# LSTM step of a graph and sequence kernel: ScalarE reads one PSUM cell per gate and half, and the two halves of h are passed on separately

## The diff under test

Each gate and half has its own PSUM cell of one column; the eight cells lie in seven banks, and the eighth bank holds the projection of x. TensorE accumulates w_lo times the first part of h, w_hi times the first part, and w_hi times the second part, all into that one cell, so that a step has 48 matmuls in place of 36 and nothing is left to reduce. The input row goes through no matmul: it stays float32 in xp, and ScalarE reads the cell with the row's column as its bias, one half at a time, in eight activations. tanh(f*c + i*g) is one activation for each half, with sigmoid(i) as its scale and f*c (kept) as its bias; VectorE computes the new c beside it. Each half of h has its own semaphores, and the tiles that a step writes exist twice. The loop over 128 steps of a block is unrolled, with the chunks of the projection between the steps; GpSimd copies the rows of h into the history once a block. The diff, cut to its core:

```diff
+            xp = [sb(f"xp{r}", [P, P, GATES], ctx=st) for r in range(2)]
+            h_rows = [sb(f"h_rows{r}", [P, P, KD], ctx=st) for r in range(2)]
+            h_parts = [sb(f"h_parts{q}", [P, KD, 2], F16, ctx=st) for q in range(2)]
+            sig_f = [sb(f"sig_f{q}", [P, KD], ctx=st) for q in range(2)]
+            tan_g = [sb(f"tan_g{q}", [P, KD], ctx=st) for q in range(2)]
+            sig_i = [sb(f"sig_i{q}", [P, KD], ctx=st) for q in range(2)]
+            sig_o = [sb(f"sig_o{q}", [P, KD], ctx=st) for q in range(2)]
+            tan_c = [sb(f"tan_c{q}", [P, KD], ctx=st) for q in range(2)]
+            kept = [sb(f"kept{q}", [P, KD], ctx=st) for q in range(2)]
+            cell = sb("cell", [P, KD], ctx=st)
...
+            GF, GG, GI, GO = range(4)
+            GATE_BANK = {(GF, 0): 0, (GG, 0): 1, (GI, 0): 2, (GF, 1): 3, (GO, 0): 4, (GI, 1): 5, (GG, 1): 6, (GO, 1): 0}
+            bP = pb[7]
+
+            def cellcol(n, h):
+                return pb[GATE_BANK[n, h]][:, 0:1]
...
+                        begin(b, r)
+                        for u in range(P):
+                            step(b, u, r)
+                            aside(i * 2 + (r + 1), 1 - r, u)
+                begin(NB - 1, 0)
+                for u in range(LAST):
+                    step(NB - 1, u, 0)
...
-                    e.wait_ge(l5_scaled, 1)
-
-                    def step(t, u, r):
-                        e.wait_ge(summed[0], t + 1)
-                        s.activation(sig_f[:, :], gate_in[:, 0, :], ACT.Sigmoid, scale=1 / W_SCALE).then_inc(f_ready, 1)
-                        e.wait_ge(summed[1], t + 1)
-                        s.activation(scan_add[:, :, 0], gate_in[:, 1, :], ACT.Tanh, scale=1 / W_SCALE)
-                        e.wait_ge(summed[2], t + 1)
-                        s.activation(scan_by[:, :, 1], gate_in[:, 2, :], ACT.Sigmoid, scale=1 / W_SCALE).then_inc(scan_ready, 1)
-                        e.wait_ge(summed[3], t + 2)
-                        s.activation(sig_o[:, :], gate_in[:, 3, :], ACT.Sigmoid, scale=1 / W_SCALE)
-                        e.wait_ge(cell, t + 1)
-                        s.activation(tan_c[:, :], scan_out[:, :, 1], ACT.Tanh).then_inc(tanh_cell, 1)
-
+                    e.wait_ge(l5_bias, 1)
+
+                    def step(b, u, r):
+                        q = u % 2
+                        done = e.snap(b * (2 * P) + (2 * u + 2))
+
+                        def squash(to, n, h, func):
+                            e.wait_ge(gates[n][h], done)
+                            return s.activation(to[q][:, h:h + 1], cellcol(n, h), func, scale=1 / W_SCALE,
+                                                bias=xp[r][:, u, n * KD + h:n * KD + h + 1])
+
+                        def tanh_of_cell(h):
+                            e.wait_ge(c_ready[h], done)
+                            s.activation(tan_c[q][:, h:h + 1], tan_g[q][:, h:h + 1], ACT.Tanh, scale=sig_i[q][:, h:h + 1],
+                                         bias=kept[q][:, h:h + 1]).then_inc(tanh_cell[h], 1)
+
+                        squash(sig_f, GF, 0, ACT.Sigmoid).then_inc(f_ready[0], 1)
+                        squash(tan_g, GG, 0, ACT.Tanh)
+                        squash(sig_i, GI, 0, ACT.Sigmoid).then_inc(c_ready[0], 1)
+                        squash(sig_f, GF, 1, ACT.Sigmoid).then_inc(f_ready[1], 1)
+                        squash(sig_o, GO, 0, ACT.Sigmoid)
+                        tanh_of_cell(0)
+                        squash(sig_i, GI, 1, ACT.Sigmoid)
+                        squash(tan_g, GG, 1, ACT.Tanh).then_inc(c_ready[1], 1)
+                        squash(sig_o, GO, 1, ACT.Sigmoid).then_inc(o_seen, 1)
+                        tanh_of_cell(1)
...
+                    def project(b, r, n):
                         e.wait_ge(l5_proj, chunks(b, n + 1))
+                        s.activation(xp[r][:, :, n], bP[:, 0:P], ACT.Identity, bias=bias[:, n:n + 1]).then_inc(l5_xp, 1)
...
+                    def keep(b, r, n):
+                        stand(e, l5_rows, b * P + n)
+                        g.tensor_copy(hist[:, bass.ds(b * P, n), :], h_rows[r][:, 0:n, :]).then_inc(l5_hist, 1)
...
+                    def step(b, u, r):
+                        q = u % 2
+                        turn = e.snap(b * P + (u + 1))
+
+                        def pair(n, k, h):
+                            m(cellcol(n, h), w_lo[:, k, n * KD + h, :], h_parts[q][:, k, 0:1], start=k == 0, stop=False, skip_group_check=True)
+                            m(cellcol(n, h), w_hi[:, k, n * KD + h, :], h_parts[q][:, k, 0:1], start=False, stop=False, skip_group_check=True)
+
+                        def last(n, k, h):
+                            m(cellcol(n, h), w_hi[:, k, n * KD + h, :], h_parts[q][:, k, 1:2], start=False, stop=k == KD - 1,
+                              skip_group_check=True).then_inc(gates[n][h], 1)
+
+                        e.wait_ge(h_first[0], turn)
+                        for n, h in ((GG, 0), (GI, 0), (GF, 1)):
+                            pair(n, 0, h)
+                        e.wait_ge(o_seen, turn)
+                        pair(GF, 0, 0)
+                        e.wait_ge(h_second[0], turn)
+                        for n, h in ((GF, 0), (GG, 0), (GI, 0), (GF, 1)):
+                            last(n, 0, h)
+                        e.wait_ge(h_first[1], turn)
+                        for n, h in ((GF, 0), (GG, 0), (GI, 0), (GF, 1)):
+                            pair(n, 1, h)
+                        e.wait_ge(h_second[1], turn)
+                        for n, h in ((GF, 0), (GG, 0), (GI, 0), (GF, 1)):
+                            last(n, 1, h)
+                        for n, h in ((GO, 0), (GI, 1), (GG, 1), (GO, 1)):
+                            if (n, h) == (GO, 1):
+                                e.wait_ge(f_ready[0], turn)
+                            pair(n, 0, h)
+                            pair(n, 1, h)
+                            last(n, 0, h)
+                            last(n, 1, h)
...
+                    def project(b, n, k):
...
+                        ins = m(bP[:, 0:P], wih[:, k, n, :], xnT[:, k * P:(k + 1) * P], start=k == 0, stop=k == KD - 1)
+                        if k == KD - 1:
+                            ins.then_inc(l5_proj, 1)
+
+                    def aside(b, r, u):
...
+                        elif u == AT_X:
+                            across(b)
+                        else:
+                            n, k = chunk_at(u)
+                            if n is not None and k < KD:
+                                project(b, n, k)
...
-                        def add_columns(n):
-                            e.wait_ge(gates[n], t + 1)
-                            v.tensor_reduce(gate_in[:, n, :], bG[n][:, 0:KD * SUMS].rearrange("p (h c) -> p h c", c=SUMS), AX.X, ALU.add).then_inc(summed[n], 1)
...
+                    def step(b, u, r):
+                        q = u % 2
+                        turn = e.snap(b * P + (u + 1))
+
+                        def keep(h):
+                            e.wait_ge(f_ready[h], turn)
+                            e.wait_ge(cell_done[h], turn)
+                            v.tensor_tensor(kept[q][:, h:h + 1], sig_f[q][:, h:h + 1], cell[:, h:h + 1], ALU.mult).then_inc(c_ready[h], 1)
+
+                        def update(h):
+                            e.wait_ge(c_ready[h], b * (2 * P) + (2 * u + 2))
+                            v.scalar_tensor_tensor(cell[:, h:h + 1], tan_g[q][:, h:h + 1], sig_i[q][:, h:h + 1], kept[q][:, h:h + 1],
+                                                   ALU.mult, ALU.add).then_inc(cell_done[h], 1)
+
+                        def first(h):
+                            e.wait_ge(tanh_cell[h], turn)
+                            v.tensor_tensor(h_parts[1 - q][:, h, 0:1], sig_o[q][:, h:h + 1], tan_c[q][:, h:h + 1], ALU.mult).then_inc(h_first[h], 1)
+
+                        def second(h):
+                            e.wait_ge(h_first[h], b * P + (u + 2))
+                            v.scalar_tensor_tensor(h_parts[1 - q][:, h, 1:2], tan_c[q][:, h:h + 1], sig_o[q][:, h:h + 1], h_parts[1 - q][:, h, 0:1],
+                                                   ALU.mult, ALU.subtract).then_inc(h_second[h], 1)
+
+                        keep(0)
+                        keep(1)
+                        first(0)
+                        second(0)
+                        first(1)
+                        second(1)
+                        update(0)
+                        update(1)
+                        v.tensor_tensor(h_rows[r][:, u, :], sig_o[q][:, :], tan_c[q][:, :], ALU.mult).then_inc(l5_rows, 1)
+
+                    all_blocks(e, step, lambda b, r, u: None, lambda b, r: stand(e, l5_hist, b + 1))
```

More of the change, by code:

```diff
@@ L45 @@
 W_SCALE = 64.0
-SUMS = 5
 NE, HID = 8, 512
@@ L715, in build @@
             w_lo = sb("w_lo", [P, KD, GATES, P], F16, ctx=st)
-            ident_b = sb("ident_b", [P, P], BF16, ctx=st)
             bias = sb("bias", [P, GATES], ctx=st)
```

(140 more changed lines are left out.)

## The computation

```python
x_proj = jnp.einsum('btd,gd->btg', x, W_ih) + b_ih + b_hh
def step(carry, xp):
    h, c = carry
    gates = xp + h @ W_hh.T
    i, f, g, o = jnp.split(gates, 4, axis=-1)
    c = jax.nn.sigmoid(f) * c + jax.nn.sigmoid(i) * jnp.tanh(g)
    h = jax.nn.sigmoid(o) * jnp.tanh(c)
    return ((h, c), h)
_, hs = jax.lax.scan(step, (h0, c0), jnp.swapaxes(x_proj, 0, 1))
```

## Where the time went without the edit

| | before |
|---|---|
| timed runs, median | 21206.71 us |
| span of the profiled execution | 21190.6 us |
| TensorE busy, matmul | 14213.9 us (67%) |
| VectorE busy | 11356.0 us (54%) |
| ScalarE busy | 6535.0 us (31%) |
| GpSimd busy | 4827.2 us (23%) |
| granted TensorE clock from 5000 to 17000 us | 0.50 |

### Profiler output for the unedited kernel

How to read it: one execution, slowest core, us unless ns; L and a number is a source line. 1 busy time by engine, 2 the same in 40 slices (tenths; PEclk the granted TensorE clock), 3 DMA queues, 4 the chain that set the end, 5 groups by cost and what they waited for, 6 DMA issues and landing times. The chain is left out here.

```text
span 21190.6 us, 686037 instructions
## 1 busy us (share of the span) xinstructions
PE 14213.9 (67%) x239911; PEld 10989.5 (52%) x240014; DVE 11356.0 (54%) x66806; ACT 6535.0 (31%) x36185; POOL 4827.2 (23%) x6858
## 2 busy tenths in 40 slices
PE   0201777775777777777777777777777773556999
PEld 0100334554666666666666666666666662333344
DVE  7201666665666666666666666666666665443222
ACT  0002772112333333333333333333333331001111
POOL 1555665551111111111111111111111101660000
PEclk9999997665555555555555555555555556667999
DMA  0000002220000000000000000000000001231000
GB/s 21 12 1 4 1 1 57 71 71 16 2 2 2 2 2 2 2 2 2 2 2 2 2 2 2 2 2 2 2 2 2 2 1 35 89 89 23 4 3 4
DMA packets 176375, 290.70 MB, mean 14 GB/s; under 512 B 88242, under 2 KB 118286, under 8 KB 173966
## 3 DMA queue, kind: packets, MB, share of 16 engines
q0 software_dynamic: 131664, 225.03, 4.2%
q1 hardware_dynamic: 42814, 40.21, 0.6%
HBM read 242.27 MB, written 22.75 MB: 13 GB/s over the span
## 5 line engine op out<-in xcount | busy, mean ns | idle before, releaser
L910 PE MATMUL bank<-xp,ident_b 128*128 (+1 forms) x25000 | 3084.3, 187 | 2654.3 <-DVE gate_in L968 2534.5
L896 PE MATMUL bank<-h_parts,w_lo 128*128 128x1 f16 x100000 | 4518.6, 166 | 453.0 <-DVE h_parts L980 439.2
L968 DVE TENSOR_REDUCE gate_in<-bank 128x2 f32<-128x10 f32 x25000 | 3371.5, 166 | 2567.2 <-PE bank L902 2561.9
L902 PE MATMUL bank<-h_parts,w_hi 128*128 128x2 f16 x100000 | 4207.4, 166 | 7.0 <-DVE h_parts L983 5.3
L910 PEld LDWEIGHTS bank<-xp,ident_b 128*128 128x128 bf16 x25000 | 2266.7, 106 | 3500.0 <-issue 2527.3
L896 PEld LDWEIGHTS bank<-h_parts,w_lo 128*128 128x128 f16 x100000 | 3640.7, 105 | 602.8 <-DVE h_parts L980 574.6
L902 PEld LDWEIGHTS bank<-h_parts,w_hi 128*128 128x128 f16 x100000 | 3633.7, 104 | 14.4 <-DVE h_parts L983 7.4
L826 ACT ACTIVATE sig_f<-gate_in 128x2 f32<-128x2 f32 x6250 | 1271.4, 203 | 6645.8 <-DVE gate_in L968 6645.8
L867 POOL CAST xp<-xf 128x128 bf16<-128x128 f32 x784 | 593.0, 756 | 10718.9 <-ACT xf L844 10653.3
L980 DVE TENSOR_TENSOR h_parts<-sig_o,tan_c 128x2 f16<-128x2 f32 x6250 | 1076.0, 172 | 1686.1 <-ACT tan_c L834 1686.1
L516 PE MATMUL bank<-diag,ones 128*128 128x512 f32 x1664 | 904.4, 626 | 1442.9 <-ACT diag L502 1434.0
(11 more groups left out here) (263 smaller groups left out, 15999.0 us busy)
## 6 DMA issues: line engine op xcount, KB each, us to landing
ar_e<-ar_table,ar_idx POOLq DMA_INDIRECT x832, 2.3
rows<-gat_table,gat_idx POOLq DMA_INDIRECT x832, 2.8
fe<-feat_table,f_idx POOLq DMA_INDIRECT x832, 2.7
sorted_edges<-stage POOLq DMA_INDIRECT x782, 2.1
gat_table<-hrow SPq DMA_DIRECT2D x49, 130.0 KB, 1.8
feat_table<-B SPq DMA_DIRECT2D x1, 6272.0 KB, 19.7
X<-in_x SPq DMA_DIRECT2D x1, 6144.0 KB
out<-X SPq DMA_DIRECT2D x12, 512.0 KB
```

What stands on the lines that cost most here:

```text
L896: m(bG[n][:, h * SUMS:h * SUMS + 1], w_lo[:, k, n * KD + h, :], h_parts[:, k, 0:1], start=False, stop=False, skip_group_check=True)
L902: ins = m(bG[n][:, h * SUMS:h * SUMS + 2], w_hi[:, k, n * KD + h, :], h_parts[:, k, :], start=False, stop=k == KD - 1, skip_group_check=True)
L910: m(bG[n][:, 0:KD * SUMS].rearrange("p (h c) -> p c h", c=SUMS)[:, 2:SUMS, :], ident_b[:, :], xp[r][:, :, bass.ds(u, 1), n * KD:(n + 1) * ...
L968: v.tensor_reduce(gate_in[:, n, :], bG[n][:, 0:KD * SUMS].rearrange("p (h c) -> p h c", c=SUMS), AX.X, ALU.add).then_inc(summed[n], 1)
```

## Measured

Run time went up by 18.4%.

| | before | after |
|---|---|---|
| timed runs, median | 21207.6 us (21200.97 to 21210.39) | 25106.35 us (25090.7 to 25117.5) |
| ratio, 95% interval | | 1.1841 (1.1824 to 1.1858) |
| span of the profiled execution | 21190.6 us | 25089.0 us |
| ScalarE busy | 6535.0 us (31%) | 13457.5 us (54%) |
| TensorE busy, matmul | 14213.9 us (67%) | 16310.8 us (65%) |

A forecast was written before the change was run, and what follows sets the result against it. ScalarE's queue was taken to bound the h-to-h chain: 0.23 + about 1.6 + about 0.3 + 0.46, given as 2.55 us a step. 6250 steps times 0.56 us adds 3500 us: 24700 us, range 23300 to 25900.

The forecast's parts named there:

- The queue of activations sets the step: ScalarE, chain from h to h: 2.55 us a step, 2.4 to 2.75, mostly ScalarE's own pace.
- A column as operand isn't overlapped and costs about 0.08 us: ScalarE activations: a column as scale or bias costs about 0.08 us, not overlapped with the next activation.
- 0.17 to 0.19 us from one new activation to the next, nine times: ScalarE's queue: after the first gate's cell, nine further activations start in order, 0.17 to 0.19 us apart, about 1.6 us.
- The last tanh takes 0.3 us: ScalarE, end of its queue in a step: the last tanh, with scale and bias, lasts about 0.3 us.
- First and second part of h take 0.46 us, and from the matmuls to the first sigmoid it is 0.23 us: Chain outside ScalarE's queue: h's parts with waits, 0.46 us; first gate's cell done and seen by ScalarE after about 0.23 us.
- Twelve matmuls more are hidden: TensorE: twelve matmuls net are added, 0.033 us each; the staggered halves hide TensorE, but not ScalarE's queue.
- The way to the other side, ScalarE unharmed by columns, about 20500 us: ScalarE keeps 0.11 us a start despite columns: about 1.88 us a step, about 20500 us; chance of faster 0.14.

## Looking back

### Why the prediction was right

The main cause: the change makes ScalarE read columns as bias and scale in all ten activations of a step, and these operands alone cost more than the whole loss. With them taken out of the changed kernel, and all its operations, their order and their waits kept, it took 19763.04 us in place of 25106.35, below the 21188.45 us of the kernel before. The step is a chain from h to h, so each tenth of a microsecond that ScalarE's queue grows is paid 6250 times.

- *The queue of activations sets the step.* Right. The step measured 2.60 us where 2.55 was forecast, and 1.86 us of it are ScalarE: 1.47 us from the first sigmoid to the start of the last tanh, and 0.39 us for that tanh.
- *A column as operand isn't overlapped and costs about 0.08 us.* Right, and slightly more: a column of zeros as bias in the kernel before made its five activations 79 to 93 ns longer (the first sigmoid 295 ns where it had been 203 ns), moved the next start from 0.11 us to between 0.18 and 0.20 us, and cost 1992 us. The Trainium skill, page "ScalarE: Activation LUTs", section "What ACT_TABLE_LOAD costs", states that each pointer operand of 128 by 1 adds about 93 ns to an activation; three of the five here agree with 92 to 93 ns, the other two came to 79 to 80 ns.
- *0.17 to 0.19 us from one new activation to the next, nine times.* The two kinds were mis-sized in opposite directions. A gate activation, which reads PSUM and has one column, started the next after 0.14 to 0.16 us; the tanh with two columns held the next one up for 0.28 us; and the last tanh started 0.18 us after the sigmoid before it, because its own input, the tanh of g, had ended only 0.03 us earlier. Together 1.47 us against 1.6 us forecast. The same section of the Trainium skill gives 186 ns plus 0.833 ns an element for an activation without pointers and an overlap of about 93 ns from one to the next; by that, one with one pointer would hold the next up for about 186 ns, an estimate. The activations that read SBUF in the run with zeros came near it (0.18 to 0.20 us), those that read PSUM didn't (0.14 us); the measurement decides.
- *The last tanh takes 0.3 us.* Too short: 399 ns on average. I had counted scale and bias as one price. With both taken out of the two tanhs of a step, and nothing else, the tanh lasted 219 ns and the kernel took 22837.39 us, 0.36 us a step less; so the two columns together cost 180 ns, about twice the price of one. No run takes out only one of them.
- *First and second part of h take 0.46 us, and from the matmuls to the first sigmoid it is 0.23 us.* The second is right, 0.23 us. The first is 0.51 us: the second part of h is now made by another operation of VectorE, with a column among its operands, which takes 222 ns where the first part takes 163 ns. Whether the column is the reason no run shows.
- *Twelve matmuls more are hidden.* Right. Without sixteen of the 48 matmuls the kernel took 25063.66 us, the same within the interval. TensorE's weight loads wait 0.97 us in each step for the first parts of the two halves of h.
- *The way to the other side, ScalarE unharmed by columns, about 20500 us.* The condition doesn't hold, but the case was real: without columns the other parts of the change, the reductions and the scan that are gone and the staggered halves, come out at 19763.04 us. That run leaves the input row, sigmoid(i) and f*c out of h, so it shows the price of the operands and not a time that a complete kernel would reach.

The mechanism was right, but that the time came so near is in part luck: the errors nearly cancel, with the queue 0.13 us less than forecast, the tanh 0.1 us more and the parts of h 0.05 us more. The forecast's own sum is off as well. Its terms as written, 0.23 + 1.6 + 0.3 + 0.46, make 2.59 us a step and not 2.55, so that it would have been about 24950 us in place of 24700.

Taking the input row out of the gate activations saved 0.54 us a step, taking scale and bias out of the tanh 0.36 us, and both together 0.85 us, 0.05 us less than the sum. Without any column the queue is short enough for other engines to show in it: the last sigmoid of o then starts 0.16 us after the tanh of g, and the first tanh 0.15 us after the sigmoid before it, 0.04 to 0.05 us after the results of TensorE and VectorE that they need. So the saving is less than what the columns add to ScalarE's queue.

### What to carry to other kernels

In a chain of short dependent operations, folding an addition into an activation's bias isn't free: count each column operand at about 0.09 us of ScalarE's queue, twice for a scale and a bias together, before setting it against the operation that it saves. Each half of a gate has a column of its own, so that the bias took eight activations in a step where four had done, which multiplies that price; taking these eight biases out saved 0.54 us a step. Find the engine whose queue the chain runs through first: here taking a third of the step's matmuls off TensorE changed the time by 0.2%. And expect less than the sum of the prices back when that queue gets shorter, because the waits for other engines then show.

### What was unexpected of the hardware

Without a column, activations that read a single PSUM element started 0.05 to 0.08 us apart and lasted 162 to 182 ns on average, against 0.11 us and 200 to 203 ns for those that read two elements of SBUF. The number of elements isn't the reason: the tanh of one element of SBUF without a column lasted 219 ns and held the next activation up for 0.10 us. So the column nearly tripled the distance between two gate activations (0.05 to 0.14 us), while they became only about 1.6 times as long (162 to 182 ns against 266 to 289 ns).

```profile
L809 ACT ACTIVATE sig_f<-bank 128x1 f32<-128x1 f32 x12500 | 2263.0, 182 | 4527.7 <-PE bank L890 4527.6
L809 ACT ACTIVATE tan_g<-bank 128x1 f32<-128x1 f32 x12500 | 2030.6, 162 | 0.0
```

These two groups are from the changed kernel with the input row taken out. That this run was 0.54 us a step faster, where 0.35 us was expected, comes from this shorter distance.
